# Three norms: roots from exp(−0.5·ln) on ScalarE instead of bit arithmetic on VectorE, and two long norms made in two parts

## The chip, the cores and the metric

The kernel runs on one core of a Trainium2 chip. The number told is the device time of one execution in microseconds. Five engines of the core run their own instruction lists and meet at semaphores: TensorE (PE, its weight loads shown as PEld), VectorE (DVE), ScalarE (ACT), GpSimd (POOL) and SyncE (SP).

## The reference, cut to what matters

For each of 16 images: eight attention heads sample an image at learned offsets, a text is appended, a linear recurrent mixer is added to the normed sequence, and a mixture of six experts is added to the normed sum.

```python
q_feat  = bilinear_sample(x, grid)                       # 1024 queries, 64 channels
h       = gelu(layer_norm(q_feat @ W_o1 + b_o1, g, b))   # first norm: 16 channels
points  = grid + (h @ W_o2 + b_o2) * 4.0 * scale         # 8 points for each query
sampled = bilinear_sample(x, points)
out     = softmax(q . keys / sqrt(8)) @ values           # keys, values = sampled @ W
h = concat([out, txt], axis=1)                           # 1024 + 77 rows of 64 channels
h = h + lds(layernorm(h))                                # second norm
h = h + experts(layernorm(h))                            # third norm
# layernorm(x) = (x - mean) / sqrt(var + 1e-5)
```

## The kernel before

A batch is one image. Its 1024 queries are eight tiles of 128, and its 1101 rows are nine tiles of 128 (the ninth is the text), in three chunks of three. Four stages work on four batches at a time: while the eight tiles of batch b are sampled, the mixer works on batch b−1 (`s` in the code), the experts on b−2 (`f`) and the rest of the experts on b−3 (`g`). Batches 0 to 3 are written out, batches 4 to 13 are five rounds of a loop with two batches each, batches 14 and 15 are written out again, and a tail without sampling ends the last three stages.

The order of each engine's instructions is written by hand: what an engine does in tile t of a batch stands in `before` and `after` (PE, ACT) or in `slot_chains` (DVE). An engine takes its list strictly in order.

- DVE, `body` (L1432): in each tile the fixed spine is `prodk` (query times key, L1139), `scores`, `smax`, `shifted` (L1152), the weighting of the gathered samples of tile t+2 (L1115), `prodv` (probabilities times values, L1157), `den`, the sums `g` of the samples of t+2 (L1130), `av` (L1164), `rden`, `H`. Between two operations of the spine `fill` takes one step of each chain of small operations that the tile has been given in `slot_chains` (L1364), and `drain` takes what is left at the tile's end. A chain that joins in the list `last` starts after `prodv`.
- PE, `body` (L719): in each tile `before(t)`, then `project(t+1)`, which writes keys and values of the next tile into the one buffer `kv` (L476) and so waits for `prodv` of this tile, then `after(t)` and the transposes of the samples of tile t+2.
- ACT, `body` (L920): in each tile `before(t)`, the tile's exponential `probs` (L779), `after(t)`, then the scaling of samples and the move of transposed samples.
- POOL (L410) issues 64 gathers for each batch (L418), eight for a tile, once DVE has written the batch's indices `idx` (L1095, in tile 4 of the batch before) and has summed the samples that the tile's buffer held.

The three norms. `offset_norm` (L1004) is the short one: in tiles 1 and 2 it takes mean and variance of 16 channels and scales. The long ones take statistics tile by tile (`bn_stats`, L1185 and L1198), then nine `bn_aggr` (L1191 in tile 0 of the next batch, L1204 at the end of tile 7), and then `norm_scale` (L1207) in tiles 1 and 0 of the next batch. All three get 1/sqrt from `rsqrt` (L969): a shift, a subtraction from a constant, and three rounds of three operations, each waiting for the one before:

```python
    V.scalar_tensor_tensor(u, y, -0.5, y, ALU.mult, ALU.mult)
    V.tensor_tensor(u, u, v, ALU.mult)
    V.scalar_tensor_tensor(y, u, 1.5, y, ALU.add, ALU.mult)
```

ACT reads the results in `normalize1` (L781, tiles 1 and 2) and `normalize2` (L788, tiles 0 and 1).

Of the kernel before, what the change touches and what calls it, by code (L numbers as in the profile page):

```python
# [29 lines left out]
P = 128  # L30
# [16 lines left out]
TOKT = 9  # L47
# [71 lines left out]
OFFSET_STEPS = 33  # L119
NORM_STEPS = 26  # L120
# [8 lines left out]
def build(nc, fm_rows, qcorn, txt, wtab, reftab, ident_in, rank_in, wqo_in, wkv_in, bo1_in, lng_in,  # L129
          lnb_in, wo2_in, bo2_in, a_in, h0_in, bst_in, cst_in, mt_in, rw1_in, rb1_in, rw2_in,  # L130
          w1_in, b1_in, w2_in, b2_in, w3_in, b3_in, out):
    with ExitStack() as ctx:
# [79 lines left out]
        ve = sb("ve", [P, TOKT])  # L212
        y0 = sb("y0", [P, TOKT])
        ny = sb("ny", [P, TOKT])
        mark = sb("mark", [P, 1])
# [71 lines left out]
        var_ready = sem("var_ready")  # L287
# [6 lines left out]
        norm_step = sem("norm_step")  # L294
        norm_ready = sem("norm_ready")
# [48 lines left out]
        def _(sp):  # L344
# [51 lines left out]
        def _(pool):  # L396
# [8 lines left out]
            nc.gpsimd.memset(batch_row[:], 0.0).then_inc(cleared, 1)  # L405

# [20 lines left out]
        def _(pe):  # L427
            pe.wait_ge(sampling_consts_in, 16 * len(SAMPLING_CONSTS))
            pe.wait_ge(cleared, 8)
# [311 lines left out]
        def _(act):  # L741
            act.wait_ge(sampling_consts_in, 16 * len(SAMPLING_CONSTS))
            act.wait_ge(cleared, 8)
# [37 lines left out]
            def normalize1(s, par, tiles):  # L781
                act.wait_ge(norm_ready, 2 * s + 1)
                for t in tiles:
                    src = H[par][:, t, :].unsqueeze(1).to_broadcast([P, 2, CH])
                    nc.scalar.activation(x1n[:, t], src, ACT.Identity, bias=nmr[0][:, t:t + 1],
                                         scale=rstd[0][:, t:t + 1]).then_inc(x1_ready, 1)

            def normalize2(s, par, tiles):  # L788
                act.wait_ge(norm_ready, 2 * s + 2)
# [74 lines left out]
            def after(b, par, t, nxt):  # L864
# [3 lines left out]
                if t == 0:  # L868
                    if R:
                        expert_relus(g, 2, 0, (2,))  # L870
# [4 lines left out]
                if t == 1:  # L875
                    if R:
                        expert_relus(g, 2, 1, (2,))
# [8 lines left out]
                if t == 2:  # L886
                    if M:
# [54 lines left out]
        def _(dve):  # L942
            dve.wait_ge(sampling_consts_in, 16 * len(SAMPLING_CONSTS))
            dve.wait_ge(cleared, 8)
# [4 lines left out]
            dve.wait_ge(cleared, 9)  # L949
            V.tensor_tensor(ref_pix[:], ref_pix[:], bo2[:].unsqueeze(1).to_broadcast([P, TILES, OFFSETS]),  # L950
                            ALU.add).then_inc(cleared, 1)
            dve.wait_ge(cleared, 10)
# [15 lines left out]

            def rsqrt(step, semaphore, y, u, v):  # L969

                I32 = mybir.dt.int32
                dve.wait_ge(semaphore, step.count())
                V.tensor_scalar(u.bitcast(I32), v.bitcast(I32), 1, None, ALU.logical_shift_right).then_inc(semaphore, 1)
                step.next()
                yield
                dve.wait_ge(semaphore, step.count())
                V.tensor_scalar(y.bitcast(I32), u.bitcast(I32), -1.0, float(0x5F375A00), ALU.mult, ALU.add).then_inc(semaphore, 1)
                step.next()
                yield
                for _ in range(3):  # L980
                    dve.wait_ge(semaphore, step.count())
                    V.scalar_tensor_tensor(u, y, -0.5, y, ALU.mult, ALU.mult).then_inc(semaphore, 1)
                    step.next()
                    yield
                    dve.wait_ge(semaphore, step.count())
                    V.tensor_tensor(u, u, v, ALU.mult).then_inc(semaphore, 1)
                    step.next()
                    yield
                    dve.wait_ge(semaphore, step.count())
                    V.scalar_tensor_tensor(y, u, 1.5, y, ALU.add, ALU.mult).then_inc(semaphore, 1)  # L990
                    step.next()
                    yield

# [10 lines left out]
            def offset_norm(b, par):  # L1004
# [26 lines left out]
                chain(V.tensor_scalar(s8a[:], s8d[:], 1.0 / OFFCH, EPS, ALU.mult, ALU.add))  # L1031
                yield
                yield from rsqrt(step, offset_step, s8c[:], s8d[:], s8a[:])
# [17 lines left out]
                assert step.n == 23  # L1051
                yield

            def offset_gelu(b):
# [4 lines left out]
                dve.wait_ge(offset_step, b * OFFSET_STEPS + 24)  # L1059
                V.reciprocal(o3[:], o3[:]).then_inc(offset_step, 1)  # L1060
                yield
                dve.wait_ge(offset_step, b * OFFSET_STEPS + 25)
# [3 lines left out]
            def positions(b, par):  # L1066

                step = Steps(b * OFFSET_STEPS, 25)
# [108 lines left out]
            def norm1_stats(s, par, tiles):  # L1177
# [9 lines left out]
                if tiles[-1] == TOKT - 1:  # L1187
                    dve.wait_ge(stat1_done, 2 * s * TOKT + TOKT)
                    dve.sem_inc(dve_passed, 1)
                    for t in range(TOKT):  # L1190
                        V.bn_aggr(mv1[:, t, :], stats1[:, t, :]).then_inc(stat1_done, 1)  # L1191
                        yield

            def norm2_stats(s, par, tiles):
# [5 lines left out]
                if tiles[-1] == TOKT - 1:  # L1200
                    dve.wait_ge(stat2_done, 2 * s * TOKT + TOKT)
                    dve.sem_inc(dve_passed, 1)
                    for t in range(TOKT):
                        V.bn_aggr(mv2[:, t, :], stats2[:, t, :]).then_inc(stat2_done, 1)  # L1204
                        yield

            def norm_scale(s, k, mv):  # L1207

                step = Steps(s * NORM_STEPS, 13 * k)
                dve.wait_ge((stat1_done, stat2_done)[k], 2 * (s + 1) * TOKT)  # L1210
                V.tensor_scalar(ve[:], mv[:, :, 1], EPS, None, ALU.add).then_inc(norm_step, 1)
                step.next()
                if k == 0:

                    dve.wait_ge(norm_step, step.count())
                    V.tensor_copy(mark[:], ve[:, 0:1]).then_inc(var_ready, 1)
                yield
                yield from rsqrt(step, norm_step, y0[:], ny[:], ve[:])
                dve.wait_ge(norm_step, step.count())
                V.tensor_copy(rstd[k][:], y0[:]).then_inc(norm_step, 1)  # L1220
                step.next()
                yield
                V.scalar_tensor_tensor(nmr[k][:], mv[:, :, 0], -1.0, y0[:], ALU.mult, ALU.mult).then_inc(norm_ready, 1)
# [140 lines left out]
            def slot_chains(b, par, nxt):  # L1364
# [18 lines left out]
                    ([norm] * nxt,  # L1383
                     [],
                     [gate_units(g, 2, (0, 1))] * R,
                     [route_shift(f)] * E + [gate_units(g, 2, (2,))] * R),
# [18 lines left out]
                     [norm1_stats(b, par, (6,))] * S + [weight_corners(b + 2, 1)] * ahead,  # L1405
                     [run(add_mixed(s, 1 - par, 2), norm2_stats(s, 1 - par, chunk(2)))] * M),
# [156 lines left out]
```

## Time and profile before

| | us |
|---|---|
| median of 3 runs | 1620.58 (1619.27 to 1620.71) |
| the profiled execution | 1618.25 |
| its span on the core | 1616.2 |
| DVE busy | 1363.5 |
| PE busy | 1310.9 |
| POOL busy | 1064.7 |
| ACT busy | 764.6 |

The span runs from the first to the last instruction that the profiler saw; the profiled execution's own time is 2.05 us longer, and 2.33 us under the median of the runs. Below, batch 5 stands for the steady batches; its eight tiles begin (by `prodk`) at 508.00, 518.31, 529.29, 542.19, 554.30, 566.26, 576.49 and 587.14, and batch 6 at 599.48.

### The profile page before, as it was taken

What the parts mean: (1) busy time and instruction counts of PE and PEld (TensorE: products, weight loads), DVE (VectorE), ACT (ScalarE), POOL (GpSimd) and SP (SyncE); (2) the same over time, 40 slices, a digit from 0 to 9 for tenths busy, and PEclk for the clock granted to TensorE, in tenths of its full rate; (3) what the DMA queues carried; (4) which work ended last, traced back from release to release, by engine and by line L of the source; (5) the groups of instructions that cost most, each with busy time, mean ns of one, the idle gap of its engine ahead of it and who ended that gap; (6) DMA issues with size and microseconds to landing.
All of it is one profiled execution on the core that took longest, in us unless ns stands there. A gap on an engine that the chain in (4) does not pass through costs nothing.

```text
span 1616.2 us, 29642 instructions
## 1 busy us (share of the span) xinstructions
PE 1310.9 (81%) x8816; PEld 1085.2 (67%) x8816; DVE 1363.5 (84%) x4210; ACT 764.6 (47%) x1985; POOL 1064.7 (66%) x1036
## 2 busy tenths in 40 slices
PE   2345577988989888988889788988889898989887
PEld 1344475766768676867768576876768586867574
DVE  2587898989999998999899898999899999998422
ACT  0213325555555545564455545555454645564533
POOL 2777777777767777677757677677767777672000
PEclk9966798999999999999999999999999999999998
DMA  4333433334333334233333334233333433331000
GB/s 127 112 112 97 125 95 122 95 104 121 105 119 107 120 101 134 81 109 115 106 107 104 117 100 127 84 105 119 104 114 102 126 95 109 92 106 36 6 6 9
DMA packets 75197, 160.55 MB, mean 99 GB/s; under 512 B 38672, under 2 KB 40080, under 8 KB 72848
## 3 DMA queue, kind: packets, MB, share of 16 engines
q0 software_dynamic: 49152, 134.28, 28.4%
q1 hardware_dynamic: 25872, 24.19, 4.9%
q8 instruction: 80, 1.31, 0.3%
q14 instruction: 93, 0.76, 0.2%
HBM read 153.89 MB, written 4.51 MB: 98 GB/s over the span
## 4 chain that ended last, share of the span: by engine, by line
PE 31%; DVE 28%; issue 19%; POOL 15%; ACT 3%; DVEq 1%; DMA 1%; SPq 0%; POOLq 0%; ACTq 0%
POOL G L418 15%; PE kv L476 7%; PE ring L604 6%; DVE G L1115 5%; PE pB L531 3%; DVE g L1130 3%; PE ring L580 3%; PE pA L444 2%; DVE av L1164 2%; DVE prodv L1157 2%; PE ring L576 2%; PE ring L606 2%; DVE states L1235 1%; DVE scores L1143 1%; PE tbank L465 1%
## 5 line engine op out<-in xcount | busy, mean ns | idle before, releaser
L418 POOL DMA_INDIRECT G<-in_fm_rows,idx x1024 | 1057.4, 1033 | 401.1 <-issue 307.1
L476 PE MATMUL kv<-wkv,sT 128*128 128x128 f32 x2048 | 295.8, 305 | 168.5 <-DVE prodv L1157 160.2
L476 PEld LDWEIGHTS kv<-wkv,sT 128*128 128x128 f32 x2048 | 272.3, 214 | 199.5 <-DVE prodv L1157 103.7
L1115 DVE TENSOR_TENSOR G<-G,w 128x512 f32<-128x512 f32 x432 | 291.8, 681 | 35.2 <-DMA G<-in_fm_rows,idx 35.2
L836 ACT ACTIVATE a<-ring,b 128x384 f32<-128x384 f32 x288 | 166.1, 580 | 166.1 <-PE ring L580 111.3
L773 ACT ACTIVATE G<-G,w 128x64 f32<-128x64 f32 x640 | 161.0, 335 | 155.3 <-DMA G<-in_fm_rows,idx 155.3
L764 ACT ACTIVATE sT<-tbank 128x512 f32<-128x512 f32 x256 | 136.9, 585 | 106.9 <-PE tbank L465 106.6
L1130 DVE TENSOR_TENSOR g<-G 128x512 f32<-128x512 f32 x256 | 173.5, 680 | 0.4 <-ACT G L773 0.4
L465 PE MATMUL tbank<-ident,g 128*128 128x128 f32 x1024 | 138.7, 280 | 18.1 <-DVE g L1130 17.9
L576 PE MATMUL ring<-X,w 128*128 128x384 f32 x288 | 124.7, 543 | 29.1 <-DVE a L1340 13.6
L465 PEld LDWEIGHTS tbank<-ident,g 128*128 128x128 f32 x1024 | 121.2, 147 | 25.8 <-DVE g L1130 20.6
L1164 DVE TENSOR_REDUCE av<-prodv 128x64 f32<-128x512 f32 x128 | 130.1, 1016 | 0.0
L604 PE MATMUL ring<-w,a 128*128 128x96 f32 x864 | 121.9, 278 | 5.3 <-DVE a L1340 3.0
L1340 DVE TENSOR_TENSOR a<-ring,a 128x384 f32<-128x384 f32 x144 | 78.7, 549 | 55.7 <-PE ring L590 55.6
L531 PEld LDWEIGHTS pA<-mt,X 128*128 128x128 f32 x960 | 117.3, 192 | 8.4 <-issue 1.5
L531 PE MATMUL pA<-mt,X 128*128 128x96 f32 x960 | 121.2, 274 | 1.3 <-DVE states L1235 1.3
L580 PE MATMUL ring<-a,w 128*128 128x384 f32 x288 | 114.0, 505 | 7.3 <-DVE states L1235 4.4
L604 PEld LDWEIGHTS ring<-w,a 128*128 128x128 f32 x864 | 109.9, 195 | 6.5 <-DVE a L1340 3.6
L1139 DVE TENSOR_TENSOR prodk<-kv,qo 128x512 f32<-128x512 f32 x128 | 87.2, 681 | 22.1 <-issue 12.1
L576 PEld LDWEIGHTS ring<-X,w 128*128 128x128 f32 x288 | 47.8, 199 | 82.8 <-DVE a L1340 26.2
L1157 DVE TENSOR_TENSOR prodv<-kv,probs 128x512 f32<-128x512 f32 x128 | 86.8, 678 | 7.6 <-ACT probs L779 7.6
L1143 DVE TENSOR_REDUCE scores<-prodk 128x64 f32<-128x512 f32 x128 | 87.0, 680 | 1.3
(135 smaller groups left out, 2122.3 us busy)
## 6 DMA issues: line engine op xcount, KB each, us to landing
qc<-in_qcorn SPq DMA_DIRECT2D x16, 1024.0 KB
G<-in_fm_rows,idx POOLq DMA_INDIRECT x1024
out<-fin SPq DMA_DIRECT2D x32, 96.0 KB
corner_w<-in_wtab SPq DMA_DIRECT2D x1, 1024.0 KB, 7.0
out<-fin SPq DMA_DIRECT2D x16, 64.0 KB
w<-in_w_in SPq DMA_DIRECT2D x2, 192.0 KB, 2.6
H<-in_txt SPq DMA_DIRECT2D x16, 19.2 KB
out<-fin SPq DMA_DIRECT2D x16, 19.2 KB
```

Of the source, the lines that this page charges most:

```text
L418: nc.gpsimd.indirect_dma_start(out=G[:, t, k * 4 * CH:(k + 1) * 4 * CH], out_offset=None, in_=fm_rows, in_offset=bass.IndirectOffsetOnAxis ...
L465: mm = nc.tensor.transpose(tbank[:, half, j, :], g2[t % 2][:, 4 * half + j, :], ident[:])
L476: mm = nc.tensor.matmul(kv[:, k, :], sT[t % 2][:, k, :], wkv[:], start=True, stop=True)
L531: nc.tensor.matmul(dst, X2[:, at:at + P], mt[:, i, :], start=(i == 0), stop=False)
L576: nc.tensor.matmul(ring[:, bank(*use), 0:CW], w1[:, m, :], X3[:, c * CW:(c + 1) * CW], start=True, stop=True).then_inc(full_of(*use), 1)
L580: nc.tensor.matmul(ring[:, bank(*use), 0:CW], w2[:, m, :], a1[:, m, :], start=True, stop=True).then_inc(full_of(*use), 1)
L604: nc.tensor.matmul(dst, a3[:, m, j * P:(j + 1) * P], w3[:, m, :], start=(m == 0), stop=False)
L773: op = nc.scalar.activation(at, at, ACT.Copy, scale=w4[par][:, t, j:j + 1])
L836: nc.scalar.activation(dst[:, m, :], ring[:, bank(*use), 0:CW], ACT.Relu, bias=bias[:, m:m + 1]).then_inc(read_of(*use), 1)
L1115: V.tensor_tensor(view, view, w4[par][:, t, 4 * k:4 * (k + PIECE)].unsqueeze(2).to_broadcast([P, 4 * PIECE, CH]), ALU.mult).then_inc(g_wei ...
L1130: op = V.tensor_tensor(g2[t % 2][:, ks], view[:, ks, 0, :], view[:, ks, 1, :], ALU.add)
L1164: V.tensor_reduce(av[:], prodv[:].rearrange("p k c -> p c k"), AX.X, ALU.add).then_inc(avsum_done, 1)
```

## The change

`rsqrt` is gone from VectorE. ScalarE takes the logarithm of variance plus epsilon and then exp of −0.5 times it, in each case right behind the exponential of a tile: the short norm in tile 2, the long ones in tiles 0, 1 and 7. Both long norms are split: six row tiles (0 to 5) are aggregated at the end of tile 6 and scaled ahead, three (6 to 8) follow where the whole norm was before. One activation table set that holds both functions is loaded at the start. The text load on SP waits for the norm's end instead of its first step.

```diff
-OFFSET_STEPS = 33
-NORM_STEPS = 26
+OFFSET_STEPS = 21
+NORM_PARTS = (slice(0, 2 * CT), slice(2 * CT, TOKT))
...
+            def rstd_offset(b):
+                act.wait_ge(offset_step, b * OFFSET_STEPS + 6)
+                nc.scalar.activation(lnv[:, 0:TILES], s8d[:], ACT.Ln, bias=eps[:, 0:1], scale=1.0 / OFFCH).then_inc(off_log, 1)
+                act.wait_ge(off_log, b + 1)
+                nc.scalar.activation(s8c[:], lnv[:, 0:TILES], ACT.Exp, scale=-0.5).then_inc(off_rstd, 1)
+
+            def rstd_norm(s, k, part):
+                tiles = NORM_PARTS[part]
+                act.wait_ge((aggr1_done, aggr2_done)[k], 2 * s + part + 1)
+                nc.scalar.activation(lnv[:, tiles], (mv1, mv2)[k][:, tiles, 1], ACT.Ln, bias=eps[:, 0:1]).then_inc((log1_done, log2_done)[k], 1)
+                act.wait_ge((log1_done, log2_done)[k], 2 * s + part + 1)
+                nc.scalar.activation(rstd[k][:, tiles], lnv[:, tiles], ACT.Exp, scale=-0.5).then_inc((rstd1_ready, rstd2_ready)[k], 1)
...
             def start():
+                nc.scalar.preload_act_table_set("natural_log_exp_and_others")
                 queries_out(0, 0)
+                rstd_offset(0)
...
-                if tiles[-1] == TOKT - 1:
-                    dve.wait_ge(stat1_done, 2 * s * TOKT + TOKT)
+                if tiles[-1] in (2 * CT - 1, TOKT - 1):
+                    part = tiles[-1] == TOKT - 1
+                    dve.wait_ge(stat1_done, s * TOKT + tiles[-1] + 1)
...
+            def norm_scale(s, k, mv, part):
+
+                tiles = NORM_PARTS[part]
+                dve.wait_ge((rstd1_ready, rstd2_ready)[k], 2 * s + part + 1)
+                V.scalar_tensor_tensor(nmr[k][:, tiles], mv[:, tiles, 0], -1.0, rstd[k][:, tiles], ALU.mult,
+                                       ALU.mult).then_inc((norm1_ready, norm2_ready)[k], 1)
                 yield
...
-                    ([gate_units(g, 1, (0, 1))] * R + [norm_scale(f, 1, mv2)] * E,
+                    ([gate_units(g, 1, (0, 1))] * R,
...
-                     [gate_units(g, 1, (2,))] * R),
-                    ([norm_scale(s, 0, mv1)] * M,
+                     [norm_scale(s, 0, mv1, 0)] * M + [norm_scale(f, 1, mv2, 1)] * E + [gate_units(g, 1, (2,))] * R),
+                    ([],
...
-                     [some(norm, 10)] * nxt,
-                     []),
-                    ([norm] * nxt,
+                     [some(norm, 6)] * nxt,
+                     [norm_scale(s, 0, mv1, 1)] * M),
+                    ([],
```

DVE, tile 0 of a batch with all four stages, from `prodk` to the first weighting of samples. Before (`ve`, `ny`, `y` belong to `rsqrt` of the third norm):

```order
L1139 TENSOR_TENSOR prodk<-kv,qo 128x512
L1340 TENSOR_TENSOR a<-ring,a 128x384
L1211 TENSOR_SCALAR ve<-mv 128x9
L1143 TENSOR_REDUCE scores<-prodk 128x64
L1340 TENSOR_TENSOR a<-ring,a 128x384
L973 TENSOR_SCALAR ny<-ve 128x9
L977 TENSOR_SCALAR y<-ny 128x9
L1148 TENSOR_REDUCE smax<-scores 128x8
L982 SCALAR_TENSOR_TENSOR ny<-y 128x9
L986 TENSOR_TENSOR ny<-ny,ve 128x9
L1152 TENSOR_TENSOR shifted<-scores,smax 128x64
L1115 TENSOR_TENSOR G<-G,w_1 128x512
```

And now, the same stretch:

```order
L1141 TENSOR_TENSOR prodk<-kv,qo 128x512
L1339 TENSOR_TENSOR a<-ring,a 128x384
L1145 TENSOR_REDUCE scores<-prodk 128x64
L1339 TENSOR_TENSOR a<-ring,a 128x384
L1150 TENSOR_REDUCE smax<-scores 128x8
L1154 TENSOR_TENSOR shifted<-scores,smax 128x64
L1117 TENSOR_TENSOR G<-G,w_1 128x512
```

Five small operations are gone from this stretch, and none has come.

DVE, the end of tile 6, from `av` to the next tile's `prodk`. Before (`stats` are the third norm's):

```order
L1164 TENSOR_REDUCE av<-prodv 128x64
L1198 BN_STATS stats<-h_0 128x6
L1168 RECIPROCAL rden<-den 128x8
L1198 BN_STATS stats<-h_0 128x6
L1173 TENSOR_TENSOR H<-av,rden 128x64
L1139 TENSOR_TENSOR prodk<-kv,qo 128x512
```

And now (`mv<-stats` is an aggregation; L1194 is the second norm's, L1211 the third's):

```order
L1166 TENSOR_REDUCE av<-prodv 128x64
L1194 BN_AGGR mv<-stats 128x2
L1204 BN_STATS stats<-h_0 128x6
L1170 RECIPROCAL rden<-den 128x8
L1194 BN_AGGR mv<-stats 128x2
L1204 BN_STATS stats<-h_0 128x6
L1175 TENSOR_TENSOR H<-av,rden 128x64
L1194 BN_AGGR mv<-stats 128x2
L1211 BN_AGGR mv<-stats 128x2
L1194 BN_AGGR mv<-stats 128x2
L1211 BN_AGGR mv<-stats 128x2 x5
L1141 TENSOR_TENSOR prodk<-kv,qo 128x512
```

Ten of twelve aggregations stand here (two more stand between `prodv` and `av`); they stood in tiles 0 and 7 before.

ACT, tile 0, from the exponential on. Before (`a` is an expert's hidden row, `qo` the next batch's queries, `x2n` the third norm's output):

```order
L779 ACTIVATE probs<-shifted 128x64
L836 ACTIVATE a<-ring,b 128x384
L749 ACTIVATE qo<-pA 128x320 x2
L791 ACTIVATE x2n<-h_1,nmr,rstd 128x64 x6
L764 ACTIVATE sT<-tbank 128x512 x2
```

And now:

```order
L798 ACTIVATE probs<-shifted 128x64
L770 ACTIVATE lnv<-mv,eps 128x6
L772 ACTIVATE rstd<-lnv 128x6
L770 ACTIVATE lnv<-mv,eps 128x3
L772 ACTIVATE rstd<-lnv 128x3
L855 ACTIVATE a<-ring,b 128x384
L755 ACTIVATE qo<-pA 128x320 x2
L810 ACTIVATE x2n<-h_1,nmr,rstd 128x64 x6
L783 ACTIVATE sT<-tbank 128x512 x2
```

Two pairs of logarithm and exponential stand ahead of what followed the exponential; tiles 1, 2 and 7 get one pair each in the same place. On PE nothing moves.

## Rows read from the trace of the kernel before

**Rows 1.** the page, busy time of each engine (share of the span) xinstructions

```profile
PE 1310.9 (81%) x8816; PEld 1085.2 (67%) x8816; DVE 1363.5 (84%) x4210; ACT 764.6 (47%) x1985; POOL 1064.7 (66%) x1036
```

**Rows 2.** gathers (L418): what ended idle time before them: us, times

```profile
  DVE idx L1095: 93.7, 15
```

**Rows 3.** POOL in order of time, first gathers: start us, us, engine, line

```profile
207.81 0.94 POOL L418 DMA_INDIRECT G<-in_fm_rows,idx  x1 [0.30 <-issue]
...
385.28 0.94 POOL L418 DMA_INDIRECT G<-in_fm_rows,idx  x1 [3.17 <-DVE idx L1095]
...
1381.18 0.94 POOL L418 DMA_INDIRECT G<-in_fm_rows,idx  x1 [4.24 <-DVE idx L1095]
```

**Rows 4.** all engines in order of time, the start

```profile
16.19 1.28 ACT L749 ACT_TABLE_LOAD   x1 [16.19 <-PE pA L444]
...
23.77 0.29 DVE L1028 TENSOR_REDUCE s8d<-o 128x8 f32<-128x128 f32 x1
...
26.51 0.29 DVE L1035 TENSOR_TENSOR o<-o,s8c 128x128 f32<-128x128 f32 x1
...
28.40 0.31 ACT L753 ACTIVATE o<-o 128x128 f32<-128x128 f32 x1 [6.16 <-DVE o L1050]
28.74 0.23 DVE L1057 TENSOR_SCALAR o<-o 128x128 f32<-128x128 f32 x1 [0.38 <-ACT o L753]
...
34.78 1.09 POOL L418 DMA_INDIRECT G<-in_fm_rows,idx  x1 [26.92 <-DVE idx L1095]
```

**Rows 5.** DVE by line and shape: busy us, mean ns of one

```profile
L982 DVE SCALAR_TENSOR_TENSOR ny<-y 128x9 f32<-128x9 f32 x96 | 16.0, 166 | 0.6
...
L1204 DVE BATCH_NORM_AGGREGATE mv<-stats 128x2 f32<-128x6 f32 x144 | 11.3, 152 | 0.3 <-DVE stats L1198 0.3
```

**Rows 6.** groups of ACT by line and shape

```profile
L773 ACT ACTIVATE G<-G,w 128x64 f32<-128x64 f32 x640 | 161.0, 335 | 155.3 <-DMA G<-in_fm_rows,idx 155.3
...
L829 ACT ACTIVATE t9b<-t9a 128x9 f32<-128x9 f32 x16 | 3.4, 210 | 10.7 <-DVE t9a L1313 9.9 <-issue 0.8
```

**Rows 7.** PE in order of time, batch 5, tiles 0 to 3 and 7

```profile
510.31 1.63 PE L576 MATMUL ring<-X,w 128*128 128x384 f32 x4 [0.22 <-DVE a L1340]
...
514.42 2.05 PE L476 MATMUL kv<-wkv,sT 128*128 128x128 f32 x16 [0.15 <-DVE prodv L1157]
...
525.65 2.05 PE L476 MATMUL kv<-wkv,sT 128*128 128x128 f32 x16 [0.98 <-DVE prodv L1157]
...
536.09 2.05 PE L476 MATMUL kv<-wkv,sT 128*128 128x128 f32 x16 [1.42 <-DVE prodv L1157]
...
549.59 2.05 PE L476 MATMUL kv<-wkv,sT 128*128 128x128 f32 x16 [1.94 <-DVE prodv L1157]
...
592.91 2.05 PE L476 MATMUL kv<-wkv,sT 128*128 128x128 f32 x16
```

**Rows 8.** ACT in order of time, batch 5, tiles 0 and 1

```profile
514.31 0.44 ACT L749 ACTIVATE qo<-pA 128x320 f32<-128x320 f32 x1 [1.75 <-PE pA L444]
...
523.92 0.24 ACT L779 ACTIVATE probs<-shifted 128x64 f32<-128x64 f32 x1
...
528.06 0.48 ACT L802 ACTIVATE X<-pB 64x384 f32<-64x384 f32 x1 [1.74 <-PE pB L543]
```

**Rows 9.** DVE in order of time, batch 5, tiles 1, 2 and 7

```profile
524.84 0.68 DVE L1157 TENSOR_TENSOR prodv<-kv,probs 128x512 f32<-128x512 f32 x1
...
538.92 0.56 DVE L1340 TENSOR_TENSOR a<-ring,a 128x384 f32<-128x384 f32 x1 [1.86 <-PE ring L590]
...
595.98 0.71 DVE L1204 BATCH_NORM_AGGREGATE mv<-stats 128x2 f32<-128x6 f32 x9
599.48 0.69 DVE L1139 TENSOR_TENSOR prodk<-kv,qo 128x512 f32<-128x512 f32 x1 [2.80 <-issue]
```

**Rows 10.** batches 6, 8: us; busy PE, PEld, DVE, ACT, POOL; PE clock; DMA

```profile
599.50:688.70 89.20, 77.63 (x543) 64.40 (x544) 83.87 (x263) 45.13 (x116) 62.73 (x62) 0.98 0.37 107
781.20:872.60 91.40, 80.56 (x543) 66.76 (x544) 83.93 (x264) 45.15 (x117) 62.66 (x62) 0.94 0.36 105
```

More of the change, by code:

```diff
@@ L211, in build @@
         mv2 = sb("mv2", [P, TOKT, 2])
[L212 to L215, printed above, removed]
+        eps = sb("eps", [P, 1])
+        lnv = sb("lnv", [P, TOKT])
         rstd = [sb(f"rstd{k}", [P, TOKT]) for k in range(2)]
@@ L405, in _ @@
             nc.gpsimd.memset(batch_row[:], 0.0).then_inc(cleared, 1)
+            nc.gpsimd.memset(eps[:], EPS).then_inc(cleared, 1)
             def start():
@@ L781, in normalize1 @@
             def normalize1(s, par, tiles):
-                act.wait_ge(norm_ready, 2 * s + 1)
+                act.wait_ge(norm1_ready, 2 * s + (2 if tiles[-1] >= 2 * CT else 1))
                 for t in tiles:
@@ L788, in normalize2 @@
             def normalize2(s, par, tiles):
-                act.wait_ge(norm_ready, 2 * s + 2)
+                act.wait_ge(norm2_ready, 2 * s + (2 if tiles[-1] >= 2 * CT else 1))
                 for t in tiles:
@@ L967, in next @@
                     self.n += 1
[L969 to L992, printed above, removed]
             def weight_corners(b, half):
@@ L1030, in offset_norm @@
                 dve.wait_ge(offset_step, step.count())
-                chain(V.tensor_scalar(s8a[:], s8d[:], 1.0 / OFFCH, EPS, ALU.mult, ALU.add))
-                yield
-                yield from rsqrt(step, offset_step, s8c[:], s8d[:], s8a[:])
+                dve.wait_ge(off_rstd, b + 1)
                 dve.wait_ge(offset_step, step.count())
@@ L1066, in positions @@
             def positions(b, par):
-                step = Steps(b * OFFSET_STEPS, 25)
+                step = Steps(b * OFFSET_STEPS, 13)
                 def chain(ins):
@@ L1186, in norm1_stats @@
                     yield
-                if tiles[-1] == TOKT - 1:
-                    dve.wait_ge(stat1_done, 2 * s * TOKT + TOKT)
+                if tiles[-1] in (2 * CT - 1, TOKT - 1):
+                    part = tiles[-1] == TOKT - 1
+                    dve.wait_ge(stat1_done, s * TOKT + tiles[-1] + 1)
                     dve.sem_inc(dve_passed, 1)
-                    for t in range(TOKT):
-                        V.bn_aggr(mv1[:, t, :], stats1[:, t, :]).then_inc(stat1_done, 1)
-                        yield
+                    for t in range(TOKT)[NORM_PARTS[part]]:
+                        op = V.bn_aggr(mv1[:, t, :], stats1[:, t, :])
+                        if t != tiles[-1]:
+                            yield
+                    op.then_inc(aggr1_done, 1)
+                    yield
             def norm2_stats(s, par, tiles):
@@ L1199, in norm2_stats @@
                     yield
-                if tiles[-1] == TOKT - 1:
-                    dve.wait_ge(stat2_done, 2 * s * TOKT + TOKT)
+                if tiles[-1] in (2 * CT - 1, TOKT - 1):
+                    part = tiles[-1] == TOKT - 1
+                    dve.wait_ge(stat2_done, s * TOKT + tiles[-1] + 1)
                     dve.sem_inc(dve_passed, 1)
[L1203 to L1223, printed above, removed]
+                    for t in range(TOKT)[NORM_PARTS[part]]:
+                        op = V.bn_aggr(mv2[:, t, :], stats2[:, t, :])
+                        if t != tiles[-1]:
+                            yield
+                    op.then_inc(aggr2_done, 1)
+                    yield
+            def norm_scale(s, k, mv, part):
[3 more added lines that the diff above has]
+                                       ALU.mult).then_inc((norm1_ready, norm2_ready)[k], 1)
                 yield
```

52 lines of the change are left out of this document (35 added, 17 removed).

## The prediction

> **What bounds the kernel now.** I read the busy times first, then what the gathers wait for, then one steady batch engine by engine.
>
> The busy times [rows 1] show no engine that is always at work: DVE 84%, PE 81%, POOL 66%, ACT 47%. So the bound changes along the span or within a batch. The gathers say where [rows 2, 3]. From the first gather of batch 0 to that of batch 2 (34.78 to 207.81, 86.5 us a batch) POOL stops for nothing but its own 0.30 us between gathers: it sets the pace. From batch 4 on it stands before each batch until DVE has written `idx`: 3.17 us at 385.28, 4.24 us at 1381.18. Between these two lie eleven batches, (1381.18 − 385.28) / 11 = 90.5 us each. Of the 93.7 us in 15 waits for `idx`, 26.92 are the start's, 3.17 come before the eleven, and two are of 0.30; so 63.0 belong to the eleven, 5.7 us each. POOL itself needs 90.5 − 5.7 = 84.8 us: the loop over DVE, PE and ACT bounds these batches, and a batch can't fall below about 84.8.
>
> Within batch 5, PE's row before `kv` (keys and values of the next tile) tells whose turn it is [rows 7]. PE waits for `prodv` 0.15 us in tile 0, 0.98 in tile 1, 1.42 in tile 2 and 1.94 in tile 3; in tile 7 it doesn't wait. A batch starts PE-bound, with DVE hidden, and becomes DVE-bound in tiles 2 to 5. Small DVE operations cost time in the second part only, and in the first they cost it if they are added to what PE must wait for.
>
> **The start.** `idx` of batch 0 comes at the end of one chain. The table load, 1.28 us, begins only when PE is done at 16.19, and moves ahead: −1.28 [rows 4]. The root stands between the end of `s8d` (23.77 + 0.29 = 24.06) and the scaling at 26.51: 2.45 us. Now ACT makes a logarithm and an exponential there. A small ACT operation of 9 columns takes 0.21 [rows 6]; a pointer operand (the bias `eps`) adds the difference between the sampling's scale, 0.335, and `probs`, 0.24, of the same shape [rows 6, 8], so 0.30 for the logarithm. One handover takes 0.03 (ACT ends at 28.40 + 0.31 = 28.71, DVE starts at 28.74, rows 4); with three of 0.04 the pair takes 0.63. Gain 2.45 − 0.63 = 1.8; the start together −3.1. Bounds: −1.3 if the pair costs what the root did, −3.7 if it cost nothing.
>
> **What leaves and joins DVE in a batch.** Three `rsqrt` go, 39 operations; at 166 ns [rows 5] that is 6.5 us of busy time, which is the upper bound of a batch's gain. As time it is less, since small operations overlap: nine aggregations, 152 ns each by themselves [rows 5], take 0.71 together [rows 9], so one follows the other after (0.71 − 0.15) / 8 = 0.07 us. Added are two multiplications `nmr` and twelve aggregations moved to tile 6 (six of each long norm); those are no new work.
>
> **The walk around batch 5**, with the shift of each tile against before:
>
> - Tile 6: twelve aggregations at 0.07 between `prodv` and the next `prodk`: +0.8. Bounds 0 (they fit beside waits) and 12 × 0.152 = +1.8.
> - Tile 7: DVE loses six aggregations and gets a few steps, −0.35, but PE's `kv` there does not wait at all [rows 7]; it runs on PE's own pace, shifted by tile 6. +0.8 stays.
> - Tile 0: PE had waited 0.22 for `a` and 0.15 for `prodv` [rows 7]; DVE is now early, so these go. +0.43.
> - Tile 1: DVE has 13 operations less and arrives early. `prodv` (524.84, rows 9) is next held by `probs`, which ended at 523.92 + 0.24 = 524.16 [rows 8] on ACT, which goes with PE: 524.16 + 0.43 + 0.05 = 524.64, against 524.84: −0.2. PE, at +0.43 with 0.98 to spare, follows it.
> - Tile 2: another 12 operations of the short norm's root are gone; with those of tile 1 DVE could be 25 × 0.07 = 1.75 us earlier at `prodv`. All of PE's wait of 1.42 goes: −0.2 − 1.42 = −1.62.
> - Tile 3: the gate operation at 538.92 waits 1.86 us for PE [rows 9], so it comes after `kv` and moves along; one wide step that was beside that wait now stands behind it, +0.2. `prodk` of tile 3: −1.42.
> - Tiles 3 to 5: DVE-bound with the same operations, PE waiting 1.94. Unchanged: −1.42 at their end.
>
> So the period shrinks by 1.4 us: eleven batches −15.4, half of it once more where the loop starts (batch 3) −0.7. Behind 1381.18 the last batch goes at POOL's pace and the tail has no sampling; there I take +0.3 for pairs in PE's way. Sum: −3.1 − 15.4 − 0.7 + 0.3 = −18.9. Profiled execution 1618.25 − 18.9 = 1599.3; the median shown was 2.33 above it, so about 1601.
>
> **Covers that I cost at nothing.** ACT gets five pairs a batch, 0.55 us each. In tile 0 two pairs (1.1 us) stand ahead of `qo`, which waited 1.75 for PE; in tile 1 one pair stands ahead of `X`, which waited 1.74 [rows 8]. Both stay hidden, with 0.6 and 1.2 to spare. For tiles 2 and 7 I have no such row; without cover they cost up to 2 × 0.55 = 1.1 a batch, 12 us in all. DVE's new waits for the roots (`nmr` in tiles 0 and 1, the short norm in tile 2) stand in front of the rest of the tile's DVE list; `prodv` (0.68) and more lie between the exponential and the first of them, so one pair is done, the second pair of tile 0 perhaps 0.3 late, in a tile with PE in front. Where the loop of two batches turns back, DVE also loses 2.80 us to issuing at 599.48 [rows 9]; that stays.
>
> **Rivals.**
>
> *The floor is PE (B).* The twelve aggregations find room beside other waits of tile 6, so +0.8 does not arise: period −2.2, 11 × 0.8 = 8.8 more, about 1592. For it: `kv` of tile 7 had no wait, so DVE was early there. Against it: tiles 3 to 5 are DVE-bound, and tile 6 comes right behind.
>
> *Each moved operation costs its whole duration (C).* 1.8 instead of 0.8 in tile 6: period −0.4, so −3.1 − 4.4 − 0.2 + 0.3 = −7.4, about 1613. Against it: nine in 0.71 us [rows 9]. [...]
>
> *PE's clock falls more often (D), the slower side.* Batch 6 took 89.20 us at a granted clock of 0.98 and batch 8 took 91.40 at 0.94, with the same work [rows 10]: a dip costs about 2.2 us. If the new schedule holds PE up in tile 6, at the start of its busy stretch, and that brings such a dip into each of the eleven batches, it costs 24.2: 1601 + 24 = about 1625. It decides the sign from 18.9 / 11 = 1.7 us a batch. Against it: PE as a whole gets busier, not idler.
>
> *ACT changes tables after all (E).* One load at the start serves all functions, if the one set is kept. Were each pair to load two tables (2 × 1.28, rows 4), five pairs a batch would add 12.8 us to ACT, of which covers of 0.6 to 1.2 hide less than half. At +5 net a batch: 11 × 6.4 over the forecast, about 1670. The Trainium skill ("ScalarE: Activation LUTs", Table sets: the hidden batching unit) says that natural_log_exp_and_others holds both functions, so logarithm and exponential take one load; no run before shows a logarithm, so the trace can't confirm it. By that rule E falls away.
>
> **Chances.** Forecast 0.54, 1592 to 1610 by itself; B 0.14; C 0.14; D 0.11; E 0.07. A measurement of this kernel can tell about 0.2%, 3.2 us, from no change: faster is below 1617.3. The forecast and B fall there; of C (1608 to 1620) about 0.08 does and 0.06 does not. D gives 0.02 for the same and 0.09 for slower, E 0.07 slower. Rounded: faster 0.75, same 0.09, slower 0.16. The range 1586 to 1618 leaves out D nearly whole, E, and the edges of B and C, together 0.2; the covers of tiles 2 and 7 without slack (+12) lie inside it.
>
> **What the new profile would show.** Right: the first gather near 31.7 instead of 34.78; PE's wait before `kv` in tile 2 of batch 5 near nothing, and DVE waiting for `probs` before `prodv` of tile 1; tile 6 about 0.8 us longer; POOL's waits for `idx` about 1.4 shorter, yet above zero; a single table load. Wrong: waits of PE for ACT in tiles 0 to 2 or 7 that were not there (a pair uncovered); DVE idle until `rstd`; aggregations spaced by 0.15 in tile 6 (C); granted clocks of 0.94 in most steady batches (D); more than one table load (E). What would break the sum as a whole is a period that stays at 90.5: then something else than DVE in tiles 0 to 3 holds the loop.

## The result: 36 us less, and the profile after

| | us |
|---|---|
| before, median of 4 runs | 1620.64 (1619.27 to 1624.80) |
| changed, median of 4 runs | 1584.49 (1584.25 to 1584.82) |
| ratio | 0.9775 (0.9757 to 0.9793) |
| profiled execution, changed | 1584.29, span 1582.5 |

The forecast was 1601, range 1586 to 1618: right in sign, too small in size, and the time lies 1.5 us under the range. Busy times of the changed kernel, against [rows 1]:

```profile
PE 1304.8 (82%) x8816; PEld 1080.9 (68%) x8816; DVE 1310.6 (83%) x3618; ACT 794.2 (50%) x2145; POOL 1055.5 (67%) x1037
```

DVE lost 592 operations and 53 us of busy time, ACT got 160 and 30. The start, all engines in order of time, against [rows 4]:

```profile
10.21 1.28 ACT L940 ACT_TABLE_LOAD   x1 [10.21 <-DMA wkv<-in_wkv_in]
...
22.16 0.29 DVE L1032 TENSOR_REDUCE s8d<-o 128x8 f32<-128x128 f32 x1
22.48 0.30 ACT L763 ACTIVATE lnv<-s8d,eps 128x8 f32<-128x8 f32 x1 [1.86 <-DVE s8d L1032]
22.81 0.21 ACT L765 ACTIVATE s8c<-lnv 128x8 f32<-128x8 f32 x1
23.11 0.29 DVE L1037 TENSOR_TENSOR o<-o,s8c 128x128 f32<-128x128 f32 x1 [0.67 <-ACT s8c L765]
```

From the end of `s8d` (22.45) to the scaling (23.11) are 0.66 us, where the sum had 0.63; the logarithm takes 0.30 and the exponential 0.21, as estimated. There is one table load. The gathers, first by what ended POOL's idle time (us, times), then the first ones of batches 0, 4 and 15, against [rows 2, 3]:

```profile
  DVE idx L1097: 66.9, 13
```

```profile
31.39 1.09 POOL L424 DMA_INDIRECT G<-in_fm_rows,idx  x1 [23.49 <-DVE idx L1097]
...
374.73 0.94 POOL L424 DMA_INDIRECT G<-in_fm_rows,idx  x1 [2.55 <-DVE idx L1097]
...
1346.24 0.94 POOL L424 DMA_INDIRECT G<-in_fm_rows,idx  x1 [1.84 <-DVE idx L1097]
```

With the rows of before this divides the span:

| stretch | before | changed | difference | forecast |
|---|---|---|---|---|
| to the first gather | 34.8 | 31.4 | −3.4 | −3.1 |
| first gather of batch 0 to that of batch 4 | 350.5 | 343.3 | −7.2 | −0.7 |
| eleven batches, to that of batch 15 | 995.9 | 971.5 | −24.4 | −15.4 |
| from there to the end | 235.0 | 236.3 | +1.3 | +0.3 |

Two rows are far off. In the third, PE's `kv` serves as the hand of a clock: the distance from one `kv` to the next gives the time of each tile. Before, batch 4's tiles 6 and 7 (batch 5's stand in [rows 7]):

```profile
495.70 1.98 PE L476 MATMUL kv<-wkv,sT 128*128 128x128 f32 x16
504.37 1.98 PE L476 MATMUL kv<-wkv,sT 128*128 128x128 f32 x16
```

Changed, from the same tile 6 to batch 5's tile 3:

```profile
482.95 1.98 PE L482 MATMUL kv<-wkv,sT 128*128 128x128 f32 x16
492.26 2.05 PE L482 MATMUL kv<-wkv,sT 128*128 128x128 f32 x16 [0.48 <-DVE prodv L1159]
501.80 1.98 PE L482 MATMUL kv<-wkv,sT 128*128 128x128 f32 x16
512.55 2.05 PE L482 MATMUL kv<-wkv,sT 128*128 128x128 f32 x16 [0.58 <-DVE prodv L1159]
521.65 2.05 PE L482 MATMUL kv<-wkv,sT 128*128 128x128 f32 x16
535.15 2.48 PE L482 MATMUL kv<-wkv,sT 128*128 128x128 f32 x16 [1.93 <-DVE prodv L1159]
```

| from the `kv` of tile to that of the next | 6 | 7 | 0 | 1 | 2 |
|---|---|---|---|---|---|
| before | 8.67 | 10.05 | 11.23 | 10.44 | 13.50 |
| changed | 9.31 | 9.54 | 10.75 | 9.10 | 13.50 |
| difference | +0.64 | −0.51 | −0.48 | −1.34 | 0.00 |
| forecast | +0.8 | −0.37 | −0.63 | −1.42 | +0.2 |

Each of these five steps stands within 0.2 us of the forecast; together −1.7 where −1.4 was forecast, 18.6 us in eleven batches. The other 5.8 are not in the walk around batch 5. The whole stretch of the eleven batches, first before, then changed, columns as in [rows 10]:

```profile
385.30:1381.20 995.90, 871.94 (x6061) 721.28 (x6061) 925.47 (x2894) 523.78 (x1367) 721.75 (x705) 0.98 0.37 108
```

```profile
374.70:1346.20 971.50, 864.38 (x6061) 716.25 (x6061) 891.17 (x2487) 543.01 (x1475) 719.53 (x704) 0.99 0.38 111
...
763.90:851.30 87.40, 77.46 (x541) 64.01 (x541) 81.09 (x227) 46.64 (x125) 63.62 (x62) 0.98 0.38 109
```

The same 6061 matmuls took 7.6 us less of PE at a granted clock of 0.99 instead of 0.98 (1 is the level of 2.4 GHz, 0.5 that of 1.2; between them lies a stretch with both). The last line is batch 8: 87.4 us at 0.98, where before had 91.40 at 0.94 [rows 10], 4.0 us less, where the walk around batch 5 gives 1.7.

The eleven batches have 88 such steps from `kv` to `kv`, and these say where the 24.4 us lie. In 76 of them the granted clock was 0.99 or 1.00 in both profiles; they give 20.4 us. That is more than 18.6, because the way into batch 5 and the other odd ones gives 1.7 us each at full clock, that into the even ones, in front of which the loop starts, turns back or ends, 2.0. In the other twelve steps the clock was at 0.76 to 0.89 in one profile or in both. They give 4.0 us, the walk's own part in them included (in batch 5's walk tile 7 gave 0.5), and all but one of them start at the `kv` of tile 3, or at that of tile 7 where the loop turns back. Below is one of each kind, first before (tile 0 of batch 6, tile 7 of batch 7), then changed (the same two):

```profile
606.46:618.12 11.66, 10.15 (x79) 8.72 (x77) 10.08 (x46) 7.35 (x19) 9.04 (x9) 1.00 0.44 120
774.49:789.34 14.85, 11.40 (x57) 8.55 (x58) 11.88 (x48) 5.92 (x16) 11.19 (x13) 0.77 0.35 103
```

```profile
593.10:603.95 10.85, 10.15 (x79) 8.73 (x77) 7.52 (x21) 6.72 (x19) 8.36 (x9) 1.00 0.34 101
757.30:770.96 13.66, 10.26 (x57) 7.53 (x58) 10.46 (x34) 6.14 (x20) 10.61 (x11) 0.88 0.37 106
```

Steps with a lowered clock were nine before and seven in the changed kernel.

These are DVE's waits in tiles 1 and 2, batch 5 of the changed kernel, in order of time:

```profile
508.25 0.36 DVE L1349 TENSOR_TENSOR fin<-ring,h 128x192 f32<-128x192 f32 x1 [2.12 <-PE ring L612]
...
511.73 0.69 DVE L1159 TENSOR_TENSOR prodv<-kv,probs 128x512 f32<-128x512 f32 x1
...
524.48 0.56 DVE L1339 TENSOR_TENSOR a<-ring,a 128x384 f32<-128x384 f32 x1 [1.86 <-PE ring L596]
```

DVE now arrives early in tile 1 and waits 2.12 us for PE ahead of `fin` (an expert chunk's output, added to `h`), which stands ahead of `shifted`. The prediction had put this wait further on, at `prodv` for `probs`; there is none there. The wait of 1.86 in tile 2 is the one of [rows 9], unchanged.

### The profile page after: what moved, and what is told of

It is laid out like the page before. It is cut to its first block, busy times and chain, and to the rows that moved or that the text cites. A ratio compares the mean times of both kernels' runs of the same rounds, so it can differ in the third digit from the quotient of the medians.

```text
span 1582.5 us, 28929 instructions
## 1 busy us (share of the span) xinstructions
PE 1304.8 (82%) x8816; PEld 1080.9 (68%) x8816; DVE 1310.6 (83%) x3618; ACT 794.2 (50%) x2145; POOL 1055.5 (67%) x1037
## 4 chain that ended last, share of the span: by engine, by line
PE 37%; DVE 22%; POOL 18%; issue 16%; ACT 5%; DMA 1%; DVEq 1%; SPq 0%; POOLq 0%; ACTq 0%
POOL G L424 18%; PE kv L482 8%; PE ring L610 6%; DVE G L1117 4%; PE pA L450 3%; PE pB L537 3%; PE ring L586 3%; PE ring L582 2%; DVE g L1132 2%; PE ring L612 2%; DVE av L1166 2%; PE tbank L471 2%; PE ring L556 2%; DVE prodv L1159 2%; DVE states L1234 1%
## 5 line engine op out<-in xcount | busy, mean ns | idle before, releaser
L424 POOL DMA_INDIRECT G<-in_fm_rows,idx x1024 | 1048.1, 1024 | 374.9 <-issue 308.0
L482 PE MATMUL kv<-wkv,sT 128*128 128x128 f32 x2048 | 290.8, 301 | 146.5 <-DVE prodv L1159 138.3
L482 PEld LDWEIGHTS kv<-wkv,sT 128*128 128x128 f32 x2048 | 267.5, 211 | 178.2 <-DVE prodv L1159 100.1
```

Source lines behind the costliest of these rows:

```text
L424: nc.gpsimd.indirect_dma_start(out=G[:, t, k * 4 * CH:(k + 1) * 4 * CH], out_offset=None, in_=fm_rows, in_offset=bass.IndirectOffsetOnAxis ...
L482: mm = nc.tensor.matmul(kv[:, k, :], sT[t % 2][:, k, :], wkv[:], start=True, stop=True)
```

## The experiments

The first theory was that fewer small operations between the 512-wide ones shorten the gathers (batches 0 to 3) and the path to `prodv` (the eleven). The rivals were that only the dependency on the root counted, and chance.

**Loose operations in batches 0 to 3.** A root's eleven operations, on tiles that nothing else uses, are put back in each of tiles 0, 1 and 2:

```diff
-                    ([gate_units(g, 1, (0, 1))] * R,
+                    ([gate_units(g, 1, (0, 1))] * R + [filler(b, 0)] * fill0,
-                    ([],
+                    ([filler(b, 1)] * fill0,
...
+                fill0 = isinstance(b, int) and b < LAG["rest"] + 1
```

> The changed kernel with 33 small operations put back on VectorE in each of batches 0 to 3, in tiles 0, 1 and 2 where the roots had stood (a shift, a subtraction, nine operations of the rounds, on 128x9, three times), reading and writing tiles that nothing else uses. Nothing waits for them. Theory A (occupancy): small operations wedged between the 512-wide ones keep VectorE without a gap, the gathers issued beside them take longer (1.2 to 2.1 us instead of 0.946), and that, not a wait, is where the 6.6 us of batches 0 to 3 came from. Then most of the 6.6 us come back: first gather of batch 4 at 379 to 382 us instead of 374.7, total 1589 to 1592. Rival B (dependency): the roots cost time as a chain that others waited for; without a reader they cost nothing, total 1584 to 1586. Rival C (phase): how long a gather takes depends on how its start falls against the 512-wide operations, by chance; the gathers get longer or shorter by up to 3 us in sum, in no order: 1582 to 1588.

Measured: 1586.4 us, first gather of batch 4 at 374.49, so 343.0 us after that of batch 0 and 343.3 without the operations. Theory A falls for these batches: loose operations cost nothing there.

**The same in the loop.** Now batches 4 to 13 get them, and batches 0 to 3 none:

```diff
+                fill0 = not isinstance(b, int)
```

> The same 33 small operations in each of batches 4 to 13, none in batches 0 to 3. Theory A, by the walk of the prediction: those in tiles 0 and 1 lie beside PE's and ACT's work (VectorE is idle for 2.3 us in tile 1) and cost nothing; the eleven in tile 2 stand ahead of prodv, for which PE now waits 0.07 us, and cost 0.8 to 1.8 us a batch, 8 to 18 us: total 1592 to 1602. Rival B (all small operations count, wherever they stand): 33 x 0.07 to 33 x 0.166, 2.3 to 5.5 us a batch: 1607 to 1639. Rival C (only the dependency counted): under 3 us, 1584 to 1587.

Measured: 1597.4, theory A's range. Batch 5's `kv` of tiles 7, 0, 1 and 2, in PE's order of time:

```profile
493.30 2.05 PE L486 MATMUL kv<-wkv,sT 128*128 128x128 f32 x16 [0.48 <-DVE prodv L1163]
502.96 2.05 PE L486 MATMUL kv<-wkv,sT 128*128 128x128 f32 x16
514.18 2.05 PE L486 MATMUL kv<-wkv,sT 128*128 128x128 f32 x16 [0.97 <-DVE prodv L1163]
524.05 2.05 PE L486 MATMUL kv<-wkv,sT 128*128 128x128 f32 x16 [0.84 <-DVE prodv L1163]
```

Distances 9.66, 11.22, 9.87: against the changed kernel +0.12, +0.47 and +0.77. The share of tile 2 is as expected (0.8); tiles 0 and 1 were to be free and cost 0.1 and 0.5.

**No split.** Nine aggregations of each long norm where they had been, one pair each:

```diff
-NORM_PARTS = (slice(0, 2 * CT), slice(2 * CT, TOKT))
+NORM_PARTS = (slice(0, TOKT),)
-                     [norm_scale(s, 0, mv1, 0)] * M + [norm_scale(f, 1, mv2, 1)] * E + [gate_units(g, 1, (2,))] * R),
+                     [norm_scale(f, 1, mv2, 0)] * E + [gate_units(g, 1, (2,))] * R),
...
-                     [norm_scale(s, 0, mv1, 1)] * M),
+                     [norm_scale(s, 0, mv1, 0)] * M),
```

> The changed kernel without the split: nine aggregations of the second norm in tile 0 and nine of the third at the end of tile 7, as before, one pair of logarithm and exponential for each long norm, in tiles 1 and 0. Theory A: tile 6 gets 0.5 us shorter; tiles 7 and 0 get up to 0.3 each longer on VectorE, most of it hidden behind PE. A gain of 0 to 0.5 us a batch, 1579 to 1584. Rival B (the split pays): the six aggregations ahead of each root hold up the normalisation and VectorE in tiles 7 to 1; 0.4 to 0.8 us a batch lost, 1589 to 1593.

Measured: 1585.0, ratio to before 0.9784 (0.9761 to 0.9806) where the changed kernel has 0.9775: no difference that can be told, and neither theory's range (1579 to 1584, 1589 to 1593). In batch 5, tile 6 did get its 0.64 us back (482.22 to 490.89, 8.67), and lost it in tile 3, which took 13.9 us instead of 13.2. The windows from the `kv` of tile 3 to the next show the clock, first without the split, then in a second profile of the changed kernel:

```profile
533.91:547.84 13.93, 11.96 (x57) 8.54 (x58) 12.87 (x39) 8.00 (x25) 8.92 (x9) 0.88 0.43 140
```

```profile
535.55:548.72 13.17, 10.56 (x58) 7.45 (x58) 12.86 (x39) 7.54 (x23) 8.85 (x9) 1.00 0.45 147
```

The granted clock was 0.88 in the one and 1.00 in the other. In the first profile of the changed kernel the same tile was at 0.88 too and took 13.9, so the 0.7 us go with the clock; whether the order without the split brings it down there is not shown. In the batches behind the loop's turn the 0.64 us was lost in other tiles, in part at a clock of 1.00: the step of tile 1 took 9.41 to 9.44 us there instead of 9.05 to 9.10, that of tile 3 13.31 instead of 13.10.

**The short norm alone** (the changes of `offset_norm`, its pair on ScalarE and the table load, put into the kernel before), **and the long ones alone** (the changed kernel with the old `offset_norm`):

```diff
-                yield from rsqrt(step, offset_step, s8c[:], s8d[:], s8a[:])
+                dve.wait_ge(off_rstd, b + 1)
```

> The kernel before with the short norm's root alone moved to ScalarE (tile 2, and the table load at the start); both long norms stay as they were. Theory A: the start gives its 3.4 us; of the steady gain tile 2 gives the most, 0.8 to 1.4 us a batch (9 to 15 us); of the 6.6 us in batches 0 to 3 a third, 2. Total 1600 to 1606. Rival B (the long norms carry the gain): start and little else, 1613 to 1617.

> The changed kernel with the short norm's root back on VectorE, as before, and the two long norms on ScalarE in two parts, as changed. Start: only the table load is gone, first gather 33.5 us. Batches 0 to 3 (from the first gather of batch 0 to that of batch 4: 350.5 us before, 343.3 in the changed kernel and 343.0 to 344.3 in the four runs so far, in all of which the short norm's root is on ScalarE). Theory C (phase): where the small operations fall against the gathers decides, and it is the short norm's chain whose later steps fall elsewhere; then 349 to 351. Rival (the kernel before was an accident of its own order): 343 to 345. Steady batches: the short norm alone gave 1.2 us of the 2.2, so the long ones give 1.0: 89.5 us a batch from batch 4 to 15 (90.5 before, 88.3 changed). Total about 1604 by C, 1598 by the rival.

Measured: 1597.3, ratio 0.9863 (0.9846 to 0.9880), and 1610.6, ratio 0.9941 (0.9916 to 0.9966). Both lie outside their ranges: the short norm alone gave more than theory A's 1600 to 1606, the long ones less than either of their two theories (1604, 1598). The gains, 1.4% and 0.6%, are together 2.0 of the 2.25% of both, which is no difference within the intervals. In the walk the short norm gives −1.1 us (the step of tile 1 falls from 10.44 to 9.32), the long ones +0.65 − 0.52 − 0.48 − 0.13 = −0.5. From the first gather to that of batch 4 it is 344.3 and 345.6 us (theory C's 349 to 351 falls); the first gather of the second kernel comes at 33.39, as expected of the table load alone.

**Order in tile 1, tile 2, and both.** Two waits that the profile shows on DVE were tried next.

```diff
# tile 1 (ScalarE's X and two relus likewise from before the exponential to behind it)
-                     [finish(g, 1 - par, 1)] * R,
-                     [some(norm, 6)] * nxt,
+                     [],
+                     [finish(g, 1 - par, 1)] * R + [some(norm, 6)] * nxt,
# tile 2: two steps of the chains later
-                     [norm] * nxt + [route_shift(f)] * E + [gate_units(g, 2, (2,))] * R),
+                     [norm] * nxt + [route_shift(f)] * E + [later(gate_units(g, 2, (2,)), 2)] * R),
```

> The changed kernel; in tile 1 VectorE adds the second chunk of the experts' output (fin, which waits 2.12 us for PE ahead of shifted) after shifted instead of before it, and ScalarE takes the tile's exponential ahead of the move X and two relus that wait for PE. Theory A: prodv of tile 1 comes 1.5 us earlier, PE's wait of 0.58 us before kv goes, and no more than that, since PE is then the last: 0.4 to 0.6 us a batch, 1578 to 1580. Rival (the waits of the two relus then hold PE's next matmuls): 0 to 1 us a batch lost, 1584 to 1595. Rival (the 2.1 us on VectorE count): 1562 to 1570.

> The changed kernel; in tile 2 VectorE's third gate operation, which waits 1.86 us for PE (the gates are spread right behind kv), comes behind av instead of ahead of the second sum g. Theory A: this wait holds VectorE where it sets the pace, as PE waits for prodv 1.93, 1.27 and 0.62 us in tiles 3 to 5; without it tiles 3 to 5 come 1.0 to 1.8 us earlier, 11 to 20 us: 1564 to 1573. POOL's waits for idx (3.7 us a batch) shrink by the same and stay above zero. Rival (PE then waits for the gate before the experts' third chunk and passes the loss on): 0 to 0.5 us a batch, 1579 to 1585.

> Both changes of order together (tile 1: shifted and its exponential first; tile 2: third gate operation behind av). Theory A: the gains add, 1.4 to 2.4 us a batch: 1558 to 1569. Rival (POOL's pace is reached or PE has no more wait to lose): no better than the better one of the two by more than 2 us.

Measured (ratios to before 0.9767, 0.9791 and 0.9765, each with an interval of 0.0035 to either side, so the distances between `kv` must tell them apart): tile 1 alone 1581.2, a little short of theory A's 1578 to 1580 (the step from `kv` of tile 0 falls by 0.68, from 10.75 to 10.07, where it said 0.4 to 0.6); tile 2 alone 1586.9, nothing gained, theory A wrong; both 1580.8, the rival's case, no better than tile 1 alone. In tile 2 the wait went away and came back in tile 3, DVE of the kernel with tile 2 alone:

```profile
524.03 0.56 DVE L1339 TENSOR_TENSOR a<-ring,a 128x384 f32<-128x384 f32 x1
...
527.86 0.36 DVE L1349 TENSOR_TENSOR fin<-ring,h 128x192 f32<-128x192 f32 x1 [0.62 <-PE ring L612]
...
529.52 0.23 DVE L1059 TENSOR_SCALAR o<-o 128x128 f32<-128x128 f32 x1 [1.30 <-ACT o L759]
```

0.62 + 1.30 = 1.92, all of what was won, and both stand ahead of `shifted`, where the changed kernel has no such wait in tile 3. Neither theory had it there (the rival spoke of PE).

**Tile 3 too, and the changed kernel beside it.** On top of both:

```diff
-                     [finish(g, 1 - par, 2)] * R + [offset_gelu(b + 1)] * nxt,
-                     [some(top, 8)] * E,
+                     [],
+                     [finish(g, 1 - par, 2)] * R + [later(offset_gelu(b + 1), 2)] * nxt + [later(some(top, 8), 2)] * E,
# ScalarE, tile 3: the exponential ahead of the GELU's, the router's and three relus
```

> The two changes of order of the last run (tile 1: exponential first; tile 2: third gate operation behind av) and the same for tile 3: there VectorE had come 1.9 us earlier and then stood 0.74 us for PE (fin) and 1.30 for ScalarE's first step of the GELU, both ahead of shifted. Now fin, the GELU's steps and the router's steps stand behind shifted, and ScalarE takes the tile's exponential ahead of the GELU's and the router's and three relus. Theory A: VectorE's 1.9 us of tile 3 come back: prodv of tile 3 about 1.9 us earlier, PE's wait before its kv near nothing, 1.4 to 2.0 us a batch in eleven batches, 15 to 22 us under the run with two places (1580.8): 1559 to 1566, with POOL waiting for idx in only some batches. Rival (moved on again): the wait turns up in tile 4 or at the GELU's chain, which feeds idx, and less than 5 us are gained: 1576 to 1581.

> The changed kernel itself once more, for a comparison on one chip: 1581 to 1588.

Measured on the same chip: 1552.2 (1549.9 to 1554.7) against 1585.0 (1582.1 to 1591.4) for the changed kernel and 1622.6 for the kernel before; ratio to before 0.9568 (0.9546 to 0.9589). That is 7 us below theory A's 1559 to 1566. PE's `kv` of tiles 2 to 4:

```profile
518.61 2.05 PE L482 MATMUL kv<-wkv,sT 128*128 128x128 f32 x16
530.16 1.95 PE L482 MATMUL kv<-wkv,sT 128*128 128x128 f32 x16
543.13 2.05 PE L482 MATMUL kv<-wkv,sT 128*128 128x128 f32 x16 [1.36 <-DVE prodv L1157]
```

The step from tile 2's `kv` to tile 3's is 11.55 us instead of 13.50, and the wait before the latter is gone; this is theory A's 1.9 us. Together with tile 1's 0.7 it is 2.6 a batch, 29 us. The theory had no term for the clock: the next step took 12.97 us at a granted clock of 1.00 in all ten batches of the loop, where the kernel with two places had 0.88 and 14.1 us in four of them. Why the clock stayed up there is not shown. POOL waits for `idx` in some batches only, 32.8 us in six waits, the start's included. Where it doesn't wait, a batch takes 84.85 us from first gather to first gather: this is the floor of about 84.8 that the prediction had worked out.

**What belongs to batches 0 to 3.** Two more runs: the changed kernel with a root's eleven operations as a chain on which the short norm waits, in these batches only, ahead of the wait for ScalarE's root; and the kernel before, profiled once more.

```diff
+                if isinstance(b, int) and 1 <= b <= LAG["rest"] + 1:
+                    yield from filler(b - 1)
+                    dve.wait_ge(fill_step, 11 * b + 1)
                 dve.wait_ge(off_rstd, b + 1)
```

> The changed kernel; in batches 0 to 3 the eleven operations of a root stand on VectorE again as a chain of which the short norm's next step waits for the last (the root itself still comes from ScalarE). From the first gather of batch 0 to that of batch 4, with the loose operations of an earlier run 343.0 us, with the short norm's root on VectorE 345.6 and gathers that take 267.6 us in sum in batches 0 to 3 (263.0 in the changed kernel). Theory (the chain): the six steps behind the root come later, fall beside the gathers in another way, and the gathers' sum goes to 266 to 269. Rival (not the chain): 262 to 264 as in the seven runs with ScalarE's root.

> The kernel before once more, with a profile, to see what of batches 0 to 3 belongs to the kernel and what to one execution. If the short norm's root on VectorE makes the gathers longer (theory), their sum in batches 0 to 3 is again 268 to 271 us and the way from the first gather of batch 0 to that of batch 4 again 349 to 352. If the first profile was one of several ways in which these batches can go (rival), the sum is 263 to 267, or POOL waits for idx instead, and the way is 344 to 348.

Measured: with the chain, first gather of batch 0 at 31.57 and of batches 3 and 4 at

```profile
290.77 0.94 POOL L428 DMA_INDIRECT G<-in_fm_rows,idx  x1 [2.66 <-DVE idx L1104]
...
379.03 0.94 POOL L428 DMA_INDIRECT G<-in_fm_rows,idx  x1 [2.56 <-DVE idx L1104]
```

The gathers themselves took 264.2 us, nearest to the rival's 262 to 264, but POOL waited for `idx` where it had not: 347.5 us, 4 more than without the chain. Neither theory had such a wait. The kernel before, first gathers of batches 0 and 4 in its second profile:

```profile
34.59 1.09 POOL L418 DMA_INDIRECT G<-in_fm_rows,idx  x1 [26.73 <-DVE idx L1095]
...
379.59 0.94 POOL L418 DMA_INDIRECT G<-in_fm_rows,idx  x1 [1.91 <-DVE idx L1095]
```

345.0 us instead of 350.5, with 265.4 us of gathers instead of 269.6, as the rival said; the eleven batches took 996.1, as in the first profile (995.9). So 5.5 of the 7.2 us in these batches were one execution's. The rest is small but stands in every profile: the three with the short norm's root on VectorE took 345.0, 345.6 and 350.5 us here, the ten with it on ScalarE and no added chain 341.9 to 344.3.

With this second profile of before and the second one of the changed kernel, the account of the eleven batches comes out alike: 25.4 us, of which 19.9 lie in 75 steps at full clock and 5.5 in the 13 others; ten steps had a lowered clock before and again seven in the changed kernel. The second profile's own time is 1615.26.

## Why the prediction was right and where it failed

- **Start**: right, −3.4 for −3.1.
- **The walk around batch 5**: right in sign, and each of its five steps within 0.2 us. The twelve aggregations cost 0.64 instead of 0.8, and the step of tile 1, where the short norm's root had held `prodv` of tile 2, gave 1.34 instead of 1.42. The pairs on ScalarE in tiles 2 and 7, for whose cover the prediction had no row, cost nothing that shows (steps of 0.00 and −0.51, where +0.2 and −0.37 were forecast at no cost for them). Three slips: in tile 1 VectorE was held by `fin`, not by `probs`; VectorE reaches tile 7 later than PE (PE waits 0.48 there now); and loose operations in tiles 0 and 1 are not quite free. Tiles 3 to 5 are unchanged at full clock (tile 3: 13.27 before, 13.17 in the second profile of the changed kernel); in the first profile tile 3 of batch 5 took 13.94 at 0.88.
- **"So the period shrinks by 1.4 us: eleven batches −15.4"**: this step failed; 24.4 were measured, 25.4 in the second pair of profiles. It took batch 5, one at full clock before, for all eleven. Two terms were mis-sized: batch 5 itself gives 1.7 in the walk (18.6 in eleven), and the even batches give 2.0, so that all steps at full clock give 20.4. A third term was put at nothing, the clock in the batches that had been below 1.00 before: up to 4.0 us go with it in the twelve steps with a lowered clock, up to 5.5 in the second pair. Rival D had named the price (2.2 us, batch 8 against 6) and guessed the sign wrong: batch 8 went from 0.94 to 0.98, and lowered steps went from nine and ten to seven. Why the clock fell less often is not shown.
- **"Half of it once more where the loop starts"**: this failed too (−7.2 for −0.7), but most of the miss was in the profile that the sum was made against. Against the second profile of before these batches gained 1.7. Why the gathers took 4 us longer in the first profile stays open. That POOL sets the pace there held in both profiles of before (0.30 us before the first gathers of batches 1 to 3), but its margin is small: eleven operations added to the short norm's chain made it wait for `idx` at once.
- **The scale**: the profiled execution of before was 2.4 us under its median, that of the changed kernel 0.2. Adding 2.33 to the forecast moved it 2 us away from the result.
- **The rivals**: C (each aggregation at its full 0.152) and E (table changes) did not happen. B's time, 1592, is nearer than the forecast, but by luck: its reason was that the aggregations would cost nothing, and they did cost, as the kernel without the split shows (8.67 against 9.31 in tile 6). The split by itself moves nothing that can be measured.

## What to carry to other kernels

A small operation is worth what the next wait behind it allows: the same eleven operations cost 0.8 us ahead of `prodv` in tile 2, 0.5 in tile 1, 0.1 in tile 0 and nothing in the batches that POOL paces. When one engine gets faster, look where its new idle time stands: here it stood ahead of the softmax's exponential in tile 1, and behind `prodv` in tile 2, from where it moved ahead of tile 3's exponential. Moving all of these waits back gave nearly as much again (1585 to 1552) as the change itself; moving the first two alone gave about 4 us, within the intervals of the ratios. Before one batch is taken for all, compare the granted clock of the others. And take two profiles before a sum is made against one: two of the same kernel differed by 5.5 us in one stretch.

## What the runs showed of the hardware

A gather's issue on POOL takes 0.95 us, and up to 2.1 beside DVE's wide operations. POOL and DVE in the first profile of the kernel before, in order of time; the first gather has no such operation beside it, the second has one or the other nearly throughout:

```profile
130.14 0.95 POOL L418 DMA_INDIRECT G<-in_fm_rows,idx  x1 [0.30 <-issue]
...
132.44 1.21 DVE L1000 TENSOR_TENSOR qc<-qc,corner_w 128x1024 f32<-128x1024 f32 x1
132.64 1.83 POOL L418 DMA_INDIRECT G<-in_fm_rows,idx  x1 [0.30 <-issue]
133.56 0.69 DVE L1115 TENSOR_TENSOR G<-G,w 128x512 f32<-128x512 f32 x1
```

Of its 1024 gathers 321 had no DVE operation of 512 or more columns with two inputs beside more than a tenth of their first 0.9 us; they took 0.946 us in the mean and one of them over 1.03, while of the 166 that had one nearly throughout half took longer (1.13 in the mean). Why only half is not shown. Small operations of 9 columns did not lengthen them: with the loose operations the 256 gathers of batches 0 to 3 took 263.4 us, without them 263.1.
